# Second layer's context attention: the two pieces of each quad that share a PSUM bank are set apart

### What does this kernel compute?

```python
def _L1_xattn_ref(x1, x2, wq, wk, wv, wo, bo):
    q = (x1 @ wq.T).reshape(b, n, HEADS, HEAD_DIM).transpose(0, 2, 1, 3)
    k = (x2 @ wk.T).reshape(b, m, HEADS, HEAD_DIM).transpose(0, 2, 1, 3)
    v = (x2 @ wv.T).reshape(b, m, HEADS, HEAD_DIM).transpose(0, 2, 1, 3)
    dots = jnp.einsum('bhnd,bhmd->bhnm', q, k) * SCALE
    attn = jax.nn.softmax(dots, axis=-1)
    out = jnp.einsum('bhnm,bhmd->bhnd', attn, v)
    out = out.transpose(0, 2, 1, 3).reshape(b, n, DIM)
    return out @ wo.T + bo
...
x = x + jnp.tanh(g_xattn[1]) * _L1_xattn_ref(_layernorm(x, axis=-1), ctx_1024, ...)
x = x + jnp.tanh(g_ffn[1]) * _L1_ffn_ref(_layernorm(x, axis=-1), ...)   # begins with self attention
```

### Which lines change?

The list of pieces of each quad is divided in two. At most one piece stands in the middle, ahead of the third block of shifted scores; at most one stands at the end, behind the weighted sums. The order over all quads is again the order in which the bank is used. ScalarE's read-out of the middle piece stands ahead of the third exponential, and VectorE's part of a middle "k" stands between the second and the third row maximum. The first pieces of the self attention all go to the middle. No instruction is added or removed.

```diff
-def bank6(t):
+def bank6(t, place):
+
     b, g = t // NG, t % NG
-    turns = [[("v", b + VBUF - 1, 0), ("k", b + KBUF - 1, 0)], [("v", b + VBUF - 1, 1), ("n", b - 1, 0)],
-             [("t", b - 1, 0), ("k", b + KBUF - 1, 1)], [("y", b - 1, 0), ("v", b + VBUF - 1, 2)]][g]
-    own = [(w, c, i) for w, c, i in turns
-           if (w in "nty" and c >= 0) or (w == "v" and VBUF <= c < NB) or (w == "k" and KBUF <= c < NB)]
-    return own + [p for i, p in enumerate(SELF0) if t == SELF0_AT + i]
+    turns = dict(middle=[("k", b + KBUF - 1, 0), ("v", b + VBUF - 1, 1), ("k", b + KBUF - 1, 1), ("v", b + VBUF - 1, 2)],
+                 end=[("v", b + VBUF - 1, 0), ("n", b - 1, 0), ("t", b - 1, 0), ("y", b - 1, 0)])[place][g]
+    w, c, i = turns
+    own = [turns] if (w in "nty" and c >= 0) or (w == "v" and VBUF <= c < NB) or (w == "k" and KBUF <= c < NB) else []
+    return own + [p for i, p in enumerate(SELF0) if t == SELF0_AT + i and place == "middle"]
...
-ORDER6 = [p for t in range(NQUAD) for p in bank6(t)] + [p for n in range(NQUAD) for p in bank6_self(n)]
+ORDER6 = [p for t in range(NQUAD) for place in ("middle", "end") for p in bank6(t, place)] + [p for n in range(NQUAD) for p in bank6_self(n)]
...
 # ScalarE
                 for j in range(NJ if t < NQUAD else 0):
+                    if j == NJ - 1:
+                        for w, b, i in bank6(t, "middle"):
+                            bank6_copy(w, b, i)
                     act.wait_ge(s("c_st"), NJ * t + j + 1)
...
                 if t < NQUAD:
-                    for w, b, i in bank6(t):
+                    for w, b, i in bank6(t, "end"):
                         bank6_copy(w, b, i)
...
 # VectorE
-            def row_max(t):
-                for q in range(4):
+            def row_max(t, heads=range(4)):
+                for q in heads:
...
                 if t + AHEAD < NQUAD:
-                    row_max(t + AHEAD)
-                for piece in bank6(t):
+                    row_max(t + AHEAD, range(0, 2))
+                for piece in bank6(t, "middle"):
                     if piece[0] == "k":
                         late_low(*piece)
+                if t + AHEAD < NQUAD:
+                    row_max(t + AHEAD, range(2, 4))
...
 # TensorE
                 for j in range(NJ):
+                    if j == NJ - 1:
+                        for w, b, i in bank6(t, "middle"):
+                            bank6_part(w, b, i)
                     shifted_scores(t, j)
                     if t + AHEAD < NQUAD:
                         scores(4 * (t + AHEAD) + j)
...
-                for w, b, i in bank6(t):
+                for w, b, i in bank6(t, "end"):
                     bank6_part(w, b, i)
```

### What did one profiled run look like?

One profiled execution on the slowest core, in us unless ns is written; L12 is line 12 of the kernel. 1 busy time (PEld: TensorE's weight loads), 2 busy tenths in 40 slices (PEclk: granted clock), 3 DMA queues, 4 the chain that ended last, 5 costly groups with the idle time before them and its releaser, 6 DMA issues. The chain is left out here.

```text
span 612.2 us, 9180 instructions
## 1 busy us (share of the span) xinstructions
PE 544.6 (89%) x3413; PEld 346.3 (57%) x3413; DVE 282.2 (46%) x659; ACT 183.5 (30%) x433; POOL 125.1 (20%) x145
## 2 busy tenths in 40 slices
PE   1989799999998789999988897789969999999995
PEld 1547564455565566666676676568725554444442
DVE  3347542122245745444566766776635212224332
ACT  0233221111124434444444454445632110000000
POOL 3021122011172522132312714333010000000000
PEclk9799969999999889999989997889979999999999
DMA  8889923499767864764442064000002000000000
GB/s 221 240 258 343 370 81 104 140 377 390 267 215 195 246 179 127 166 174 126 121 108 71 1 253 161 0 3 1 2 22 76 11 1 1 0 1 0 28 18 9
DMA packets 47087, 78.15 MB, mean 128 GB/s; under 512 B 6867, under 2 KB 36543, under 8 KB 46941
## 3 DMA queue, kind: packets, MB, share of 16 engines
q1 hardware_dynamic: 43841, 68.32, 36.4%
q0 software_dynamic: 3200, 9.22, 4.7%
HBM read 63.97 MB, written 12.13 MB: 124 GB/s over the span
## 5 line engine op out<-in xcount | busy, mean ns | idle before, releaser
L1369 PE MATMUL pb<-ring,big 128*128 128x512 f32 (+2 forms) x320 | 108.7, 593 | 2.3 <-DVE big L1320 1.2
L1369 PE MATMUL pb<-split 128*100 128x362 f32 (+2 forms) x320 | 72.5, 323 | 6.5 <-issue 3.1
L1369 PEld LDWEIGHTS pb<-ring,big 128*128 128x128 f32 (+2 forms) x320 | 44.1, 166 | 59.4 <-issue 54.9
L1171 DVE TENSOR_REDUCE nmx<-pb 100x1 f32<-100x361 f32 x128 | 62.5, 527 | 25.5 <-PE pb L1369 24.7
L1369 PEld LDWEIGHTS pb<-split 128*100 128x100 f32 (+2 forms) x320 | 57.6, 187 | 17.2 <-issue 6.9
L847 ACT ACTIVATE big<-pb 121x400 f32<-121x400 f32 (+1 forms) x96 | 47.9, 504 | 19.7 <-PE pb L1369 16.7
L1369 PE MATMUL pb<-big,arena 121*32 121x100 f32 (+3 forms) x1072 | 48.3, 266 | 1.5 <-ACT arena L703 1.2
L1341 DVE SCALAR_TENSOR_TENSOR ctxbuf<-pb,ctxbuf 128x256 f32<-128x256 f32 x48 | 23.2, 484 | 55.5 <-PE pb L1369 54.7
L1369 PE MATMUL pb<-hT,ring 128*128 128x400 f32 x128 | 43.8, 502 | 0.5 <-DVE big L1320 0.5
L1369 PE MATMUL pb<-hT,wgu 128*128 128x400 f32 (+1 forms) x96 | 40.1, 570 | 2.0 <-DVE big L1147 0.8
L634 POOL TENSOR_TENSOR shift<-consts,nmx 100x400 fp32r<-100x400 f32 x32 | 27.5, 866 | 68.5 <-DVE nmx L1171 68.4
(11 more groups left out here) (242 smaller groups left out, 778.0 us busy)
## 6 DMA issues: line engine op xcount, KB each, us to landing
ring<-in_L_ffn_gate_up_proj SPq DMA_DIRECT2D x12, 1024.0 KB, 10.4
split<-kx_dram SPq DMA_DIRECT2D x64, 181.0 KB, 3.9
ring<-in_L_ffn_down_proj SPq DMA_DIRECT2D x12, 512.0 KB, 7.9
kx_dram<-split POOLq DMA_DIRECT2D x16, 362.0 KB, 5.0
ctxbuf<-in_L_ffn_gate_up_proj SPq DMA_DIRECT2D x4, 1024.0 KB, 9.4
ring<-in_L_ffn_W_experts SPq DMA_DIRECT2D x4, 1024.0 KB, 11.7
split<-qx_dram SPq DMA_DIRECT2D x64, 50.0 KB, 2.5
ctxbuf<-in_ctxT SPq DMA_DIRECT2D x6, 361.0 KB
```

Of the source, the lines that this page charges most:

```text
L1171: nc.vector.tensor_reduce(nmx[:, t % 4, q:q + 1], PB[SB[n % 3]][0:T, 0:CTX], AX.X, ALU.max, negate=True) \
L1369: return nc.tensor.matmul(o, l, r, start=start, stop=stop)
```

### What were the times without the change?

| | |
|---|---|
| time, median of 3 runs | 613.23 us (611.43 to 614.02) |
| profiled execution | 613.97 us, span 612.2 us |
| TensorE matmuls busy | 544.6 us, 89% of the span |
| VectorE busy | 282.2 us, 46% |
| ScalarE busy | 183.5 us, 30% |
| GpSimd busy | 125.1 us, 20% |
| mean granted TensorE clock | 0.956 |

### Faster or slower?

The edit saved 2.5% of the run time.

The changed kernel took 597.33 us (median; 596.76 to 598.96) against 613.55 us for the kernel before on the same chip: ratio 0.9746, 95% interval 0.9716 to 0.9777, which is 16.2 us less. The profiled execution has a span of 595.2 us against 612.2 us.

A forecast was written before the change was run, and what follows sets the result against it. TensorE was taken to bound the stage, busy for 18.05 of 20 us. About 12 us of idle time and 11 us of drain, less 10 us for left-over waits and new breaks, gave 13 us saved: 600 us, range 591 to 608.

The forecast's parts named there:

- The mechanism: In bank 6, each quad's second piece waits for the first's read-out; scores and sums between them would cover 1.95 us.
- the gain: On TensorE, waits at bank 6 plus pipeline drain, before anything was taken off: at most 23 us.
- The idle time, put at 12 us: TensorE's waits between two pieces of bank 6, self attention's first pieces included: about 12 us in all.
- A wait costs more than the idle time shown: At bank 6 TensorE's pipeline also drains: some 0.4 us more for each of about 28 waits, 11 us at best.
- 10 us taken off for left-over waits and new breaks: Tight read-outs of a middle "k" and an "n", and breaks between unlike matmuls, would cost 10 us of the gain.
- All of it on the path: The net 13 us saved on TensorE would all shorten the kernel, since later stages wait for TensorE too.
- The rival, exponentials and row maxima held up in every quad: Queued behind the middle read-out, they delay each quad's scores: no gain, about 614 us; chance 0.06 within half a per cent.

The follow-up runs named there:

- the second profile of the changed kernel: The changed kernel run once more, with nothing altered, beside the kernel before on one chip: 595.13 us, ratio 0.9687 (0.9629 to 0.9745).

### Why was the prediction right, and where its parts were not?

The prediction was 600 us, 591 to 608, 13 us saved; 597.33 us came, 16.2 us saved (ratio 0.9746, interval 0.9716 to 0.9777). The mechanism was the one predicted. That the number came so near is in part luck: the gain was set some 4 us too high, and what was taken off it some 9 us too high.

**The main cause.** TensorE bounds this stage, and 24 times it stood idle between two neighbouring pieces of bank 6 until the first had been read out: 12.7 us. With about half a quad of other matmuls between the two pieces all 24 waits are gone, and the stage's two stretches take 115.6 us in place of 134.9 us, of which 1.6 us are the half clock that only the profile of the kernel before had. With the two pieces put side by side at the end again, in the changed kernel's own order, the kernel took 618.62 us, ratio 1.0083 (1.0047 to 1.012): the whole gain is in what stands between them, and none in the new order.

**The idle time, put at 12 us: right.** It measured 12.7 us in 24 waits, where the prediction counted about 28.

**A wait costs more than the idle time shown, put at 0.4 us more for each of about 28 waits, 11 us: right in kind, too high.** TensorE's busy time in the stage fell by 8.0 us, from 120.99 us to 113.00 us, with the same instructions. The half clock in two quads of the kernel before is 1.6 us of that: the same two quads with the same waits took 10.77 us there and 9.19 us at full clock in a kernel that had its pieces apart in quads 0 to 19 only. That leaves 6.4 us for 24 waits. In quads 4 to 19, at full clock and with no other waits, it was 5.2 us (73.89 against 68.70 us) for 16 waits, 0.32 us each. The piece "v" shows what it is, here in the middle of a quad of the changed kernel:

```profile
273.53 1.02 PE L1375 MATMUL pb<-wc,ctxbuf 128*121 128x256 f32 x4
...
274.20 0.55 PE L1375 MATMUL pb<-split 128*119 128x200 f32 x2
```

From its first matmul's start to its last one's end 1.02 us pass, but the scores right behind it start 0.67 us after it. The difference is paid only when the next matmul has to wait for this one's result. The Trainium skill, page "TensorE: Matmul & The Clock Gate", section "Step-by-step: what each phase is for", says that the drain of one matmul overlaps the fill of the next, so that only a lone one pays it. The trace agrees in kind. By the page's 128 cycles at 2.4 GHz the drain alone would be 0.05 us, an estimate; the traces have 0.32 us for a wait, and how the rest divides was not measured.

**10 us taken off for left-over waits and new breaks: the step that failed.** About 1.2 us came back: 1.0 us in waits for row maxima and 0.2 us in one for a normalised row. The prediction feared that the read-out of a middle "k" would end about when the end piece comes. It did, with 0.23 us to spare, which is enough for no wait at all. The terms are then 12.7 us of idle time, 6.4 us that counted as busy, 1.6 us of clock and 1.2 us back: 19.5 us against 19.4 us, which must agree, since the terms are parts of the two lengths. Without the clock the stage gave about 18 us. The profiled span fell by 17.0 us, since its quad 4 began 2.4 us later; over all kernels measured that start varied between 220.3 and 226.9 us.

**That margin was real and thin.** With VectorE's part of the "k" put behind two more row maxima, quads 4 to 19 took 74.8 us in place of 68.7 us, in eight waits of 0.7 us, and the kernel 601.35 us. With the middle piece right ahead of the weighted sums they took 73.3 us, in eight waits of 0.48 us behind a "k" only. With the middle piece one block of scores earlier, waits showed at the other gap, behind the "n", and the quads took 72.7 us. So by these stretches the place chosen is the best of the three tried.

**All of it on the path: right.** With the pieces apart in quads 0 to 19 only, those quads took 68.7 us as in the full change, and the rest 5.4 us longer than there. So the gain of the first part came without that of the second, and the second part has its own. Everything behind the stage took 254.2 us before and after.

**The rival, exponentials and row maxima held up in every quad: did not come.** In quads 4 to 19 TensorE is busy for 68.70 of 68.70 us. The one place where VectorE holds TensorE up for long is quad 28. There VectorE's row maxima stand behind an addition that took 2.45 us while GpSimd spread the queries (2.87 us); a like addition earlier in the stage, beside no spreading, took 0.56 us. TensorE waited 1.7 us for the row maximum, and 0.6 us there in the kernel before, where the addition took 2.44 us too.

### What carries over to other kernels?

When two pieces of work share one PSUM bank, count what stands between them on TensorE and compare it with the whole read-out: matmul latency beyond its issue time, the copy, and every further engine in it. Put enough independent matmuls between them on both sides, and place the read-out in the other engines' order as carefully as the matmuls: two row maxima ahead of it cost 6 us here. Price such a wait at its idle time and about 0.3 us more. A read-out that ended 0.23 us ahead of the next piece cost nothing, so a near miss is no reason to deduct. One that ended just in time cost up to 0.3 us without a wait in the matmuls' rows: look at the weight loads' rows too.

### What did the runs show of the hardware?

The start of the stage varied between 220.3 and 226.9 us, although the kernels issue the same TensorE instructions up to there. In quad 2 TensorE comes to the first scores of the next batch, which need that batch's loaded keys and queries. It waits there, without a releaser in the profile ("issue"), and both the wait and the clock after it differ. After a wait of 3.09 us (the kernel before) and one of 4.00 us (the changed kernel):

```profile
216.30:218.80 2.50, 2.49 (x13) 1.96 (x14) 1.28 (x3) 1.01 (x2) 0.00 (x0) 0.60 0.98 321
218.80:220.30 1.50, 1.50 (x27) 1.21 (x27) 0.76 (x2) 0.22 (x1) 0.65 (x1) 0.53 0.79 286
```

```profile
217.50:220.00 2.50, 2.48 (x10) 2.38 (x10) 1.07 (x2) 0.58 (x2) 0.00 (x0) 0.50 0.99 298
220.00:223.80 3.80, 3.80 (x35) 3.00 (x34) 1.51 (x3) 1.24 (x4) 0.84 (x1) 0.52 0.18 61
```

After a wait of only 1.20 us (pieces apart in quads 0 to 19 only):

```profile
215.00:217.70 2.70, 2.58 (x37) 2.18 (x38) 2.04 (x4) 1.21 (x3) 0.88 (x2) 1.00 0.95 226
```

At a granted clock of 0.50 (1.2 of 2.4 GHz) a shift matmul takes 0.57 us in place of 0.36 us. From the matmul ahead of this wait to quad 4, 6.8 us passed with the wait of 1.20 us and 12.4 us with that of 4.00 us. So 2.8 us of longer wait and 2.8 us of lower clock moved the stage by 5.6 us, a third of what the change is worth.

The clock also fell behind shorter waits. In the kernel before it was half from 312.6 to 315.4 us, behind waits of 0.65 and 0.81 us; with waits of 0.67 and 0.81 us at the same places in the kernel with pieces apart in quads 0 to 19 only, it stayed at 1.00. That fall cost 1.6 us, and the one behind a wait of 1.7 us in the second profile of the changed kernel 1.5 us.
